# The head of a second FFN: earlier loads, another order on VectorE, and both x tiles transposed behind the whole output projection

### What does this kernel compute?

```python
x = x + 0.5 * ffn(layernorm(x))      # FFN 1024 -> 2752 -> 1024, relu, NF4 weights, LoRA of rank 16, biases
x = x + attention(layernorm(x))      # 32 heads of 32, 8 kv heads, rope, top-8 chunks of 16 keys by chunk maximum,
                                     # then softmax(final) @ v, and @ wo.T
x = x + 0.5 * ffn(layernorm(x))      # the same FFN and the same weights again

def ffn(z):
    y1 = z @ w_up + b_up + z @ w_up_lora_a @ w_up_lora_b
    x2 = relu(y1)
    return x2 @ w_down + b_down + x2 @ w_down_lora_a @ w_down_lora_b
```

### What was edited?

Loads: `f2.load_first` waits for all transposed scores (`s_st`) and for the values of group 6 in place of those of group 7; `wf` changes its place in SBUF with `xt`; weight unit 0 is loaded ahead of `up_a`, and `b_up` moves to `load_rest`. Values of group 7 go to bank 3 of `psc` instead of `po`, and wait for the last chunk maximum instead of the division of group 6. VectorE: `lora_high(1)` and `lora_low(1)` each move behind an addition, and `x_lo(0)` moves to just ahead of `x_lo(1)`; ScalarE takes `deviation(1)` ahead of `x_hi(0)`. TensorE: `project_out(1, 1)` moves ahead of `turn(0)`.

```diff
--- before.py
+++ after.py
@@ -639,12 +639,12 @@
     with ExitStack() as under:
         m = Space(nc, under, "f2")
         hilo = m.sb("hilo", [P, 4, 2, UNIT], F32R)
-        xt = m.sb("xt", [P, 2, DK, OWN], F32R)
+        wf = m.sb("wf", [P, 4, UNIT])
         upb = m.sb("upb", [STACK, HP], F32R)
         xa = m.sb("xa", [STACK, OWN], F32R)
         m.sb("under_constants", [P, 1080])
         early = m.sb("early", [P, sum(EARLY_SIZES)])
-        wf = m.sb("wf", [P, 4, UNIT])
+        xt = m.sb("xt", [P, 2, DK, OWN], F32R)
         upa = m.sb("upa", [P, DK, 4, RANK], F32R)
         bup = m.sb("bup", [P, HT + 2])
         stats = m.sb("stats", [P, TM, 2, 6])
@@ -713,12 +713,11 @@
         sp.dma_start(wf[:, n % WB, :], w_dram[n, :, :]).then_inc(s_w[n % WB], 16)
 
     def load_first(sp):
+        load_weights(sp, 0)
         sp.dma_start(upa_raw, d["up_a"]).then_inc(s_lora[0], 16)
-        load_weights(sp, 0)
         sp.dma_start(upb_raw[0:STACK, :], d["up_b"][0:STACK, :]).then_inc(s_lora[1], 16)
         for n in range(1, WB):
             load_weights(sp, n)
-        sp.dma_start(bup[:, 0:HT], d["b_up"]).then_inc(s_bias, 16)
         sp.dma_start(dna_raw, d["down_a"]).then_inc(s_lora[2], 16)
         sp.dma_start(dnb_raw[0:STACK, :], d["down_b"]).then_inc(s_lora[3], 16)
 
@@ -728,6 +727,7 @@
                 sp.wait_ge(s_y, half * TM + t + 1)
                 cols = slice(half * HALF, (half + 1) * HALF)
                 sp.dma_start(y_rows[:, t, cols], res[:, t, cols]).then_inc(s_store, 16)
+        sp.dma_start(bup[:, 0:HT], d["b_up"]).then_inc(s_bias, 16)
         sp.dma_start(bdn[:], d["b_down"].to_broadcast([P, D])).then_inc(s_res, 16)
         for n in range(WB, UNITS):
             load_weights(sp, n)
@@ -867,8 +867,8 @@
         w_hi(1)
         deviation(0)
         w_hi(2)
+        deviation(1)
         x_hi(0)
-        deviation(1)
         x_hi(1)
         for n in range(EARLY, UNITS):
             w_hi(n)
@@ -1317,6 +1317,10 @@
 
             return slice(h * HD, (h + 1) * HD)
 
+        def values(G):
+
+            return psc[:, GROUP - 1, :] if G == N - 1 else po
+
         def nth(G, t):
 
             return OT * G + OT - 1 - t
@@ -1330,7 +1334,8 @@
                 if k == 0:
                     sp.dma_start(x[:], x_dram.rearrange("(t p) d -> p t d", p=P)).then_inc(s_x, 16)
 
-            sp.wait_ge(s_pv, N)
+            sp.wait_ge(s_st, EXPS * N)
+            sp.wait_ge(s_pv, N - 1)
             f2.load_first(sp)
 
             sp.wait_ge(s_mm, HALVES * OT)
@@ -1459,9 +1464,9 @@
                 dve.wait_ge(s_pv, G + 1)
 
                 after(dve, s_ol, G - 1)
-                dve.reciprocal(inv[:, G % 2, :], po[:, OWN:2 * OWN]).then_inc(s_inv, 1)
+                dve.reciprocal(inv[:, G % 2, :], values(G)[:, OWN:2 * OWN]).then_inc(s_inv, 1)
                 dve.wait_ge(s_inv, G + 1)
-                dve.tensor_tensor(o[:, G % 2, :], po[:, 0:OWN], inv[:, G % 2, :], ALU.mult).then_inc(s_o, 1)
+                dve.tensor_tensor(o[:, G % 2, :], values(G)[:, 0:OWN], inv[:, G % 2, :], ALU.mult).then_inc(s_o, 1)
             for t in reversed(range(OT)):
                 rows(0, t)
             rows(1, 1)
@@ -1483,11 +1488,10 @@
             seq = Count(dve, f2.s_seq)
             f2.lora_high(dve, 0)
             f2.lora_low(dve, 0)
-            f2.lora_high(dve, 1)
             f2.w_lo(dve, 0)
             add_x(0, 0)
             f2.moments(dve, seq, 0, 0)
-            f2.lora_low(dve, 1)
+            f2.lora_high(dve, 1)
             f2.w_lo(dve, 1)
             add_x(0, 1)
             f2.moments(dve, seq, 0, 1)
@@ -1496,13 +1500,14 @@
             f2.normal(dve, 0)
             add_x(1, 0)
             f2.moments(dve, seq, 1, 0)
-            f2.x_lo(dve, 0)
+            f2.lora_low(dve, 1)
             f2.w_lo(dve, 2)
             add_x(1, 1)
             f2.moments(dve, seq, 1, 1)
             f2.spread(dve, seq, 1)
             f2.invert(dve, seq, 1)
             f2.normal(dve, 1)
+            f2.x_lo(dve, 0)
             f2.x_lo(dve, 1)
             f2.vector(dve)
 
@@ -1553,10 +1558,13 @@
                     pe.wait_ge(s_p, EXPS * (G + 1))
                     pe.wait_ge(s_dg, OT * (G + 1))
 
-                    after(pe, s_o, G)
+                    if G == N - 1:
+                        pe.wait_ge(s_cm, 1 * OT * N)
+                    else:
+                        after(pe, s_o, G)
                 v = va[:, j, G, 0:HD] if sums else va[:, j, G, HD:2 * HD]
                 for h in range(GROUP):
-                    ins = pe.matmul(po[head(h), sums * OWN + FROM[j]:(sums + 1) * OWN], v, prob[:, G % 2, h, AT[j]:AT[j] + WIDE[j]],
+                    ins = pe.matmul(values(G)[head(h), sums * OWN + FROM[j]:(sums + 1) * OWN], v, prob[:, G % 2, h, AT[j]:AT[j] + WIDE[j]],
                                     start=(j == 0), stop=(j == QT - 1))
                 if j == QT - 1 and sums:
                     ins.then_inc(s_pv, 1)
@@ -1595,8 +1603,8 @@
             project_out(0, 0)
             project_out(0, 1)
             project_out(1, 0)
+            project_out(1, 1)
             f2.turn(pe, 0)
-            project_out(1, 1)
             f2.turn(pe, 1)
             f2.tensor(pe)
```

### What does the profiler show before the change?

The page is one execution under the profiler, slowest core; times in us unless marked ns, Lnnn a source line. Parts: engine busy times, 40 slices in busy tenths (PEclk is TensorE's granted clock), DMA queues, the critical chain, the costliest instruction groups (busy, mean ns, idle before and its releaser), DMA issues. The chain is left out here.

```text
span 724.9 us, 8668 instructions; the slowest of 8 cores (718.0 to 724.9 us)
## 1 busy us (share of the span) xinstructions
PE 616.2 (85%) x3312; PEld 480.7 (66%) x3312; DVE 511.4 (71%) x867; ACT 423.4 (58%) x435; POOL 96.3 (13%) x88
## 2 busy tenths in 40 slices
PE   1597999999999999806896399989879589999998
PEld 1375777777788788605675265545447489998886
DVE  5989999999959997135369587786725656554542
ACT  5689998999699995014488444444442134443431
POOL 0000000000000000035454133334340000000000
PEclk9998999999999999956899558777899789999999
DMA  8943545454786544175300301010007045445541
GB/s 251 324 146 145 199 149 188 161 203 152 219 272 195 197 177 183 50 233 167 100 12 11 116 7 53 11 50 30 30 1 212 25 156 169 163 159 178 189 156 58
DMA packets 31561, 99.57 MB, mean 137 GB/s; under 512 B 4224, under 2 KB 5376, under 8 KB 31168
## 3 DMA queue, kind: packets, MB, share of 16 engines
q1 hardware_dynamic: 31136, 98.50, 40.7%
q0 software_dynamic: 384, 0.52, 0.3%
HBM read 72.79 MB, written 26.21 MB: 137 GB/s over the span
## 5 line engine op out<-in xcount | busy, mean ns | idle before, releaser
L319 ACT ACTIVATE f_wf<-f_wf 128x2048 f32<-128x2048 f32 (+1 forms) x144 | 244.6, 1764 | 13.1 <-DVE f_wf L435 12.1
L569 PE MATMUL f_ps<-f_xt,f_hilo 128*128 128x512 f32 x528 | 126.3, 396 | 4.2 <-DVE f_hilo L458 4.2
L600 PE MATMUL f_ps<-f_hilo,f_ht 128*128 128x512 f32 x528 | 120.9, 389 | 1.3 <-DVE f_hilo L458 1.3
L569 PEld LDWEIGHTS f_ps<-f_xt,f_hilo 128*128 128x128 f32 x528 | 100.8, 191 | 28.4 <-DVE f_hilo L458 4.6
L600 PEld LDWEIGHTS f_ps<-f_hilo,f_ht 128*128 128x128 f32 x528 | 99.0, 188 | 22.8 <-DVE f_hilo L458 1.7
L762 DVE TENSOR_TENSOR f_hilo<-f_wf,f_hilo 128x1024 fp32r<-128x1024 f32 x44 | 53.9, 1225 | 40.1 <-ACT f_hilo L851 40.0
L851 ACT ACTIVATE f_hilo<-f_wf 128x1024 fp32r<-128x1024 f32 x44 | 46.4, 1054 | 38.1 <-PE f_ps L927 31.7
L902 PE MATMUL f_ps<-f_xt,f_hilo 128*128 128x256 f32 x528 | 66.8, 283 | 0.0
L902 PEld LDWEIGHTS f_ps<-f_xt,f_hilo 128*128 128x128 f32 x528 | 64.8, 192 | 0.1
L1393 ACT ACTIVATE at_prob<-at_pst 128x512 f32<-128x512 f32 (+1 forms) x64 | 34.1, 543 | 52.5 <-PE at_pst L1547 37.4
L927 PE MATMUL f_ps<-f_hilo,f_ht 128*128 128x512 f32 x264 | 62.4, 395 | 0.0
(11 more groups left out here) (170 smaller groups left out, 822.5 us busy)
## 6 DMA issues: line engine op xcount, KB each, us to landing
f_wf<-codes SPq DMA_DIRECT2D x44, 512.0 KB, 5.1
weights<-f_wf SPq DMA_DIRECT2D x44, 512.0 KB, 2.7
f_wf<-weights SPq DMA_DIRECT2D x44, 512.0 KB, 3.7
qk_wnat<-w_qkv SPq DMA_DIRECT2D x12, 512.0 KB, 5.1
at_wnat<-w_o SPq DMA_DIRECT2D x8, 512.0 KB, 3.4
f_under_h<-x SPq DMA_DIRECT2D x4, 512.0 KB, 9.8
f_under_x<-x SPq DMA_DIRECT2D x1, 2048.0 KB, 13.4
x<-f_under_x SPq DMA_DIRECT2D x8, 256.0 KB, 3.2
```

The costliest lines, as they stand in the source:

```text
L319: act.activation(chunk(i), chunk(i), ACT.Prelu, scale=scale, bias=bias, alpha=alpha).then_inc(s_chain, 1)
L569: pe.matmul(out, w[wi][:, k, :], xt[:, xi, k, :], start=(k == 0 and wi == 0 and xi == 0), stop=False)
L600: ins = pe.matmul(out, ht[:, hi, j, t * P:(t + 1) * P], w[wi][:, jj, :], start=(j == 0 and hi == 0 and wi == 0), stop=False)
```

### How long did it take before?

| what | value |
|---|---|
| time, median of 3 runs | 729.8 us (729.71 to 733.32) |
| the profiled execution: time, span of its slowest core | 726.65 us, 724.9 us |
| spans of the 8 cores in it | 718.0 to 724.9 us |
| TensorE matmuls, VectorE, ScalarE: busy | 85%, 71%, 58% of the span |
| last transposed scores of group 7 on TensorE | 536.16 us |
| last Exp of group 7 on ScalarE | 536.69 us, for 0.87 us |
| first load of the second FFN issued | 544.64 us |
| VectorE waits for the raw LoRA matrix `up_b` (L747) | 7.00 us, until 555.27 us |
| its cast (L747), its low part (L758), one `w_lo` (L762) | 1.62, 3.08 and about 1.22 us |
| last addition (L1480) begins, `xn` of tile 1 (L780) begins, and takes | 577.02 us, 580.11 us, 0.81 us |
| first `up` matmul of the second FFN | 587.76 us |

### Did it help?

Run time went down by 2.4%.

The changed kernel takes 712.8 us (711.7 to 714.4 in the executions that are compared) where the kernel before takes 729.8 us: ratio 0.9759, 95% interval 0.9725 to 0.9793. That is faster, by 17.0 us, and the forecast was 717.3 us, a gain of 12.5 us, with 714.0 to 721.0 as its range. In some executions of either kernel two or more cores ran at a lower granted clock for a long stretch and took 10 us or more longer, so the ratios leave the worst of these out and the experiments are judged by the stretch that the change touches, read core by core.

The account below looks back on a forecast made before the run. TensorE, through its pauses, was taken to set the time: projection from 542.2 us plus 22.2 us, then 3.9 and 3.47 us, put the first inner product at 571.8 us, 12.6 us earlier; 717.3 us predicted, between 714.0 and 721.0.

Parts of the forecast that it names:

- The pauses: TensorE around the projection: its 96 matmuls were to run without a pause, 4 x 5.55 = 22.2 us, to 564.4 us.
- The last values: TensorE's values of group 7, waiting for the last Exp (ends about 537.6 us), were to start 2.3 us earlier.
- VectorE keeping up: VectorE beside the projection: its 7.00 us wait for up_b goes; 5.7 us of work just fits the fourth part's 5.55.
- from the trace to the time: First inner product at 571.8 us against 584.45, 12.6 us earlier; units behind keep their pace; 717.3 us predicted.
- The way to the other side: Late up_b and weights delay VectorE's additions; TensorE pauses, several up units run at lower clock: about 733 us (slower: 0.02).

### Why the prediction had the direction right and the size too small

**The main cause.** TensorE no longer pauses between the attention and the second FFN. The stretch from the end of the seventh group's values to the first `up` matmul of the second FFN fell from 49.4 to 36.3 us (medians of the eight cores), 13.1 us, and the stage behind it kept its pace (70.31 us from the first `up` to the first `down` before, 70.36 after).

**Which part of the change did it.** The loads for the second FFN, issued 7 us earlier, bring the LoRA matrix `up_b` so early that VectorE, which normalises the tiles behind it in its order, no longer holds up the first transposes. The kernel before with these loads alone, VectorE's and TensorE's orders left old, lost the whole pause before the first transposes (5.8 to 7.8 us on the eight cores), and the stretch shrank by 8.4 us. Transposing both tiles behind the whole projection, alone, gave 6.2 us, but it removes the same pause by another way: taken back out of the changed kernel it cost 0.4 us. With the loads late but all else changed it cost 1.7 us. The new bank for the last group's values is a gain of its own: with the old bank put back the stretch was 3.7 us longer. Everything but the bank thus gives 9.4 us, and the bank 3.7.

**The pauses: right.** The prediction had the wait for the division of the previous group (2.43 us) and the long pause before the first transposes disappear, and the fourth part of the projection go back to the full clock. All three came so: the 96 matmuls took 22.06 us, 22.2 were forecast.

**The last values: mis-sized, 1.5 us.** Their start was moved 2.3 us earlier, behind the last Exp. That Exp was read as 0.87 us long; the trace has 0.60 us, to 537.29 us, and the start came about 2.5 us earlier. The larger error is their duration. It was kept as the trace before had it, 4.7 us. About half of it had run at a granted clock of 0.50, half of the full 2.4 GHz, behind that same pause. Without the pause they took 3.23 us at 1.00; with the old bank put back the pause, the 0.50 and 4.77 us all returned. The clock was counted for the long pause and forgotten for the short one. The Trainium skill ("TensorE: Matmul & The Clock Gate", Part 1) says that an idle TensorE falls to half rate, 1.2 GHz; the 0.50 here agrees.

**VectorE keeping up: nearly.** Its wait for `up_b` was to go, and its work between the last two additions, 5.7 us, was said to just fit the 5.55 us of the fourth part. The wait fell from 7.00 to 1.30 us on the slowest core. The last addition was late by 0.89 us there by 1.08 us on one other and by 0.28 or 0.29 us on the remaining six; the second transposes start 4.2 us behind the last product on most cores, where 3.9 were forecast. From there to the first inner product it took the 3.47 us of before, as forecast.

**The step that failed: from the trace to the time.** The gain in the stretch was nearly right: 12.6 us were forecast, 13.1 came on the median core. But the forecast took it off the median time, 729.8 us, as if it were the gain of the medians, while the trace it read was of an execution of 726.65 us. Between the two traced executions the time fell by 13.8 us (726.65 to 712.81). On their slowest cores the stretch fell from 50.2 to 36.7 us, and everything outside it took 674.8 us before and 674.3 after. The other 3.15 us of the 17.0 are the distance of the traced execution of the kernel before from its median; that of the changed kernel is its median.

That distance belongs to how far the slowest core stands above the others, since the slowest core sets the time. A part of it lies in the stretch itself: in the trace before, the four cores with the longest stretch (50.2 to 51.2 us) were the four with the longest span (721.7 to 724.9 us), and the four others had 48.2 to 48.6 us and 718.0 to 719.3 us. For the four slow ones the stretch gives 50.6 - 36.3 = 14.3 us, not 13.1. This is one trace. Another part goes with the clock. Of 19 further executions of the kernel before, eight had the slowest core at a mean clock of 0.894 or less, with 728.6 to 732.9 us; the eleven without had a median of 727.4 us. All six compared executions of the changed kernel had 0.901 or more, with 711.3 to 714.4 us. Between executions at like clocks the gain is 14.8 us, and over all 19 it is 16.0 us. So of the 17.0 us, 13 to 14 are the stretch, shown; the 3 to 4 us left are how far the slowest core stood above the others in the executions before, and 1.2 us of that are the five that were timed first, which lay above the later 19, perhaps by chance.

Whether the change itself makes the low clock of the slowest core rarer, or six executions were lucky, is open. Long stretches at a low clock, in executions left out of the comparison, came in three of nine executions of the changed kernel and in seven of 26 of the kernel before, and some of the variants, which differ little from it, met them in most of theirs. Nothing here says that they become rare.

**The way to the other side** that was named, late additions, a long pause and several `up` units at the lower clock, for about 733 us, did not occur: the first `up` units ran 2.88 us each, as before.

### What carries over to other kernels?

When a pause of TensorE goes away, price again what ran right behind it: its duration in the old trace may hold the lower clock, also behind a pause of only 2.4 us (4.7 us became 3.2 here). A wait of a helper engine for a load can be cured by an earlier load or by putting the urgent work ahead of the wait; the two gains are not added, since each takes the same pause (8.4 and 6.2 us alone, 9.4 together). Before a gain is taken off a median, compare the profiled execution's own time and its slowest core's mean clock with it.

### What did the runs show of the hardware?

- Behind a pause of 2.43 us the granted clock was 0.50 when TensorE went on: 540 to 542 us in the trace before, and 536 to 538 us with the old bank put back. Without the pause it stayed at 1.00. In the same trace before, a pause of 1.87 us in the attention, ahead of 481.81 us, was also followed by 0.50, and one of 1.27 us, ahead of 529.99 us, by 1.00. In the pause of 6.41 us the clock was still 0.79 on average in the first 3.8 us and 0.50 in the rest.
- There is a third level. In the profiled execution of the early loads alone, core 5 ran most of the second FFN, 577 to 705 us, at a granted clock of 0.81 (the six cores without it at 1.00), and needed 151.5 us from the first `up` matmul to the end where those took 138.4. The Trainium skill ("TensorE: Matmul & The Clock Gate", Part 1) says that a peak-current limit holds a die at 13/16 of the clock once three of its cores run dense matmuls. The level agrees, 0.81. The condition does not agree with most of what these traces show: with all eight cores in the second FFN, the changed kernel's cores ran at 1.00 from 575 to 700 us, and in that one execution it was two cores of the die and not four.
- Loads beside the projection did not slow its matmuls. With the first transposes put back between the third and the fourth part, the first three parts took 16.62 us on core 3, 5.54 us each, while the core's DMA moved 226 GB/s on average (540 to 556.5 us); the fourth took 5.70 us with no transfer running, all at a clock of 1.00.
